# Attention over causal heads on 8 cores: scoring two steps in a row in the second half

## The chip, the cores and the metric

The kernel runs on 8 NeuronCores of one Trainium2 chip, four to a die. Each core takes one sequence of 512 tokens of width 128 and works through the whole layer alone; the weights are the same on all. The metric is the device time in microseconds (us) of the slowest core. The engines are TensorE (PE in the rows, PEld its weight loads), VectorE (DVE), ScalarE (ACT), GpSimd (POOL) and SyncE (SP, which issues DMAs here). Each works through its own list of instructions in order and waits on semaphores that others raise.

## The reference, cut to what matters

For each sequence: `x = x + attention(layernorm(x))`, then `x = x + experts(layernorm(x))`. The attention has 16 query heads of width 64, one shared key and value head, rotary positions and a causal mask:

```python
q = apply_rope(pos, (x @ Wq) heads) * DIM_HEAD ** -0.5     # 16 heads x 64
k = apply_rope(pos, x @ Wk);  v = x @ Wv                    # one head
sim = where(causal, -max, q @ k.T);  sim = sim - max(sim)
out = (softmax(sim) @ v, heads side by side) @ Wo
```

The second half of the layer routes every token to 2 of 8 experts, which share a gated network of width 512 and differ by low-rank updates of rank 16.

## The kernel before, in words

Tokens stand in four tiles of 128. The attention runs in 8 rounds (`ROUNDS`), numbered 0 to 7: rounds 0 to 3 are the first half of the queries (tiles 0 and 1), rounds 4 to 7 the second half (tiles 2 and 3). A round takes four heads. It has four steps (`ROUND_STEPS`), numbered 0 to 3: steps 0 and 1 are the first tile of the half with two heads each, steps 2 and 3 the second tile. Step n of all 32 belongs to round n // 4. In the second half a step of tile 2 sees 3 tiles of keys (384 columns for each head), a step of tile 3 sees 4 (512 columns).

A step passes through these helpers:

- `score(n)` (TensorE, lines 1081 and 1083): four matmuls, for each of two heads one with the high and one with the low part of the keys. In the second half the two heads lie in two PSUM banks, 0 and 1 for even steps, 2 and 3 for odd ones, so it waits until the maxima of step n - 2 are done.
- `row_max(n)` (VectorE, line 557): one instruction for each head adds the mask, copies the scores to `probs` and takes the row maximum. It waits for `score(n)`.
- `exponents(n)` (ScalarE, line 886): one exponential for each head, in place, with the row sums.
- `turn_probs(n)` (TensorE, line 1095): transposes the probabilities, 6 or 8 blocks of 128x128, into PSUM. In the second half all steps use the same two banks, 4 and 5, so it waits until `copy_turned(n - 1)` has emptied them; in the first half two banks take turns.
- `copy_turned(n)` (ScalarE, line 895): copies them from PSUM to `probs_T`.
- `mix_values(r, p)` (TensorE, line 1111): multiplies the probabilities of a whole round with the values, for head pair p, a round later.

Around them, once a round, TensorE has `project_queries(r + 1)` (line 1032), `transpose_queries(r + 1)` (line 1063) and `project_heads(r - 2)` (line 1121). VectorE scales the projected queries (`scale_queries`, line 498), GpSimd rotates them (`rotate`, line 323) for `transpose_queries`, and ScalarE and VectorE split the turned queries into a high and a low part (`high_queries`, line 870, and `split_queries`). `scale_heads` (VectorE) multiplies the mixed heads by the inverse row sums, which `flip_inverse` sends through a DMA to memory and back.

The order on each engine is written out by hand in a loop over n. On TensorE, in a round of the second half, it is: `score(0)`, `project_queries`, `turn_probs(-2)`, `score(1)`, `project_heads`, `turn_probs(-1)`, `score(2)`, `transpose_queries`, `turn_probs(0)`, `mix_values(0)`, `score(3)`, `turn_probs(1)`, `mix_values(1)`, where steps are counted from the round's first, and -2 and -1 are the last two of the round before. On ScalarE it is: `exponents(0)`, `copy_turned(-2)`, `exponents(1)`, `copy_turned(-1)`, `high_queries`, `copy_turned(0)`, `exponents(2)`, `copy_turned(1)`, `exponents(3)`. The last rounds carry the start of the experts for tiles 0 and 1: at the end of round 6 `turn_normalised(0)`; in round 7, which has no queries left to project, `score_experts(0)` after `turn_probs(-2)`, `rank_inputs(0)` after `score(2)`, `turn_masks(0)` at the end. ScalarE's `copy_logits(0)` stands in round 7 between `copy_turned(-2)` and `exponents(1)`, and VectorE's choice of experts (`first_slot(0)` and on) between the maxima of steps 1 and 2.

Of the kernel before, what the change touches and what calls it, by code (L numbers as in the profile page):

```python
# [38 lines left out]
COUPLES = PAIRS // 2  # L39
ROUNDS = HALVES * COUPLES  # L40
ROUND_STEPS = HT * 2
# [49 lines left out]
def layer(nc, x_dram, first_w_dram, wq_dram, wo_dram, gate_dram, down_drams, rope_dram, inv_dram, out_dram):  # L91
    with ExitStack() as ctx:
# [319 lines left out]
        def _(dve):  # L412
# [135 lines left out]
            def row_max(n):  # L548
                r, s, l, p, i = step_of(n)
                dve.wait_ge(scores_ready, n + 1)  # L550
                if n == 0:
                    dve.wait_ge(mask_ready, 2)
                wait_reuse(dve, probs_turned, n - ROUND_STEPS + 1)
                wait_reuse(dve, exp_done, 2 * (n - ROUND_STEPS + 1))

                for h in range(2):
                    nc.vector.tensor_tensor_reduce(  # L557
                        out=probs[s][:, h, 0:(i + 1) * P], in0=scores(n)[:, h, 0:(i + 1) * P],
                        in1=mask[:, S - (i + 1) * P:], scale=-1.0, scalar=3e38, op0=ALU.add, op1=ALU.min,
                        accum_out=neg_max[:, s, h:h + 1]).then_inc(max_ready, 1)  # L560
# [179 lines left out]
            for n in range(STEPS):  # L740
                r, s, l, p, i = step_of(n)
                if s == 0 and r >= 2:
                    scale_heads(r - 2)
                row_max(n)
                if n > 0:
                    row_reciprocal(n - 1)
                if s == 0 and r >= 1:
                    flip_inverse(r - 1)
                if s == 0 and 1 <= r < ROUNDS - 1:
                    scale_queries(r + 1)  # L750
                if s == 1 and r >= 2:
                    add_to_x(r - 2)
                if s == 2 and 1 <= r < ROUNDS - 1:
                    split_queries(r + 1)
                if n == 0:
                    rotate_first_half(1)
                if n == 2:
                    split_queries(1)
                if n == 3:
                    split_keys(1)  # L760

                if r == COUPLES + 1 and s == 2:
                    row_stats(1, tiles(0))
                    variances(1, tiles(0))
                    guard_variances(1, tiles(0))
                if r == COUPLES + 1 and s == 3:
                    refine_roots(1, tiles(0), 3)
                    normalise(tiles(0))
                if r == COUPLES + 3 and s == 0:
                    split_tokens(0)  # L770
                if r == COUPLES + 3 and s == 1:
                    first_slot(0)
                    first_best(0, 0)
                    other_experts(0)
                if r == COUPLES + 3 and s == 2:
                    second_slot(0)
                    first_best(0, 1)
                    widen_masks(0)
                if r == COUPLES + 3 and s == 3:
                    split_ranks(0)  # L780
# [240 lines left out]
        def _(pe):  # L1021
# [6 lines left out]
            def project_queries(r):  # L1028
                a, c = divmod(r, COUPLES)
                for l in range(HT):  # L1030
                    i = HT * a + l
                    last = nc.tensor.matmul(projected[r][:, l * 2 * P:(l + 1) * 2 * P], xnT[:, i * P:(i + 1) * P],  # L1032
                                            wq[c], start=True, stop=True)
                last.then_inc(q_in_psum, 1)
# [33 lines left out]
            def score(n):  # L1068

                r, s, l, p, i = step_of(n)  # L1070


                wait_reuse(pe, max_ready, 2 * (n - (2 if r < COUPLES else 1)))
                if n == COUPLES * ROUND_STEPS:
                    pe.wait_ge(k_ready, 2)
                together = r < COUPLES
                for h in range(2):
                    q = q_split[r % 2][:, h, s * P:(s + 1) * P]
                    out = scores(n)[:, h, 0:seen_keys(i)]

                    nc.tensor.matmul(out, q, k_hi[:, 0:seen_keys(i)], start=h == 0 or not together, stop=False,  # L1081
                                     skip_group_check=True)
                    last = nc.tensor.matmul(out, q, k_lo[:, 0:seen_keys(i)], start=False, stop=h == 1 or not together,  # L1083
                                            skip_group_check=True)
                last.then_inc(scores_ready, 1)

            def turn_probs(m):
                r, s, l, p, i = step_of(m)
                pe.wait_ge(exp_done, 2 * m + 2)


                wait_reuse(pe, probs_T_ready, m - 1 if r < COUPLES else m)
                for h in range(2):
                    for j in range(i + 1):
                        last = nc.tensor.transpose(turned(m)[:, h, j * P:(j + 1) * P],  # L1095
                                                   probs[s][:, h, j * P:(j + 1) * P], ident[:, :])
                last.then_inc(probs_turned, 1)
# [19 lines left out]
            def project_heads(r):  # L1117
                pe.wait_ge(heads_T_ready, r + 1)
                for l in range(HT):
                    for p in range(2):  # L1120
                        last = nc.tensor.matmul(mixed[:, l * P:(l + 1) * P],  # L1121
                                                heads_T[:, (p * HT + l) * P:(p * HT + l + 1) * P],
                                                wo[:, 2 * (r % COUPLES) + p, :], start=(p == 0), stop=(p == 1))
                last.then_inc(wo_done, 1)
# [13 lines left out]
            def score_experts(a):  # L1138
                pe.wait_ge(gate_loaded, 16)

                pe.wait_ge(x2_high, a + 1)
                for l in range(HT):
                    i = HT * a + l
                    last = nc.tensor.matmul(logits_ps[a][:, l * E:(l + 1) * E], x2T[:, i * P:(i + 1) * P],
                                            gate_w[:, :], start=True, stop=True)
                last.then_inc(scored, 1)
# [9 lines left out]
            def rank_inputs(a):  # L1156

                pe.wait_ge(w_split, 2)
                pe.wait_ge(x2_ready, a + 1)

                if a == 0:
                    pe.wait_ge(logits_ready, 1)
                else:
                    pe.wait_ge(mask_T_ready, 1)
                for m, n in enumerate(("a_gate", "a_up")):
                    product(z_ps[m], n, 0, x2_hi[:, half(a)], x2_lo[:, half(a)], True, True).then_inc(z_in_psum, 1)
# [108 lines left out]
            fill(QUERIES_FILL)  # L1275
            pe.wait_ge(k_ready, 1)
            pe.wait_ge(q_ready, 1)
            for n in range(STEPS):
                r, s, l, p, i = step_of(n)
                if s == 0 and r >= 1:  # L1280
                    pe.wait_ge(q_ready, r + 2)
                if n == 2:

                    pe.wait_ge(q_ready, 2)

                    pe.wait_ge(late_q_copied, 1)
                score(n)
                if n == 1:
                    transpose_queries(1)
                if n == 3:  # L1290
                    turn_keys(1)
                if r == 1 and s == 0:
                    pe.wait_ge(wq_loaded[1], 16)
                if s == 0 and 1 <= r < ROUNDS - 1:
                    project_queries(r + 1)
                if s == 1 and r >= 2:
                    project_heads(r - 2)
                if s == 2 and 1 <= r < ROUNDS - 1:
                    transpose_queries(r + 1)
                if r == COUPLES + 3 and s == 2:  # L1300
                    rank_inputs(0)
                if n >= 2:
                    turn_probs(n - 2)
                if n == ROUND_STEPS + 2:
                    pe.wait_ge(wo_loaded, 16)

                    pe.wait_ge(late_k_copied, 1)
                    pe.wait_ge(v_ready, 2)
                if s == 2 and r >= 1:
                    mix_values(r - 1, 0)  # L1310
                if s == 3 and r >= 1:
                    mix_values(r - 1, 1)

                if r == COUPLES + 2 and s == 3:
                    turn_normalised(0)
                if r == COUPLES + 3 and s == 0:
                    score_experts(0)
                if r == COUPLES + 3 and s == 3:
                    turn_masks(0)


            turn_probs(STEPS - 2)
            project_heads(ROUNDS - 2)
# [113 lines left out]
```

## Time and profile before

| what | value |
|---|---|
| runs | 137.61, 139.51 and 138.35 us; median 138.35 us |
| profiled execution | 137.22 us |
| its span on core 2, the slowest | 135.4 us (133.6 to 135.4 us over the cores) |
| TensorE matmuls busy | 125.1 us |
| VectorE busy | 98.1 us |
| ScalarE busy | 88.2 us |
| GpSimd busy | 39.3 us |

The span is what the profiler sees between the first and the last instruction of a core; the profiled execution's own time holds 1.8 us more around it. Rounds 4 to 7 take from 43.35 to 91.43 us of the span. Matmuls are pipelined: a row's duration includes the time in which the next matmul is already streaming, so the cost of a group of matmuls on TensorE is the distance from its start to the start of the next group.

### The profile page before, as it was taken

How to read it: one execution, taken by the hardware profiler on the slowest of the kernel's cores; microseconds unless marked ns; L12 is line 12 of the kernel's file. 1: busy time of each engine (PE TensorE's matmuls, PEld its weight loads, DVE VectorE, ACT ScalarE, POOL GpSimd, SP SyncE). 2: the span in 40 equal slices, each digit the busy share in tenths (PEclk: the TensorE clock that was granted, in tenths of full speed). 3: DMA queues.
4: the chain of work that ended last, by engine and by line, in shares of the span. 5: the costliest groups of instructions: out<-in, count | busy, mean ns of one | idle time of the engine just before them, and what ended most of it. 6: DMA issues, size and time to landing. Idle time of an engine off the chain costs nothing.

```text
span 135.4 us, 2823 instructions; the slowest of 8 cores (133.6 to 135.4 us)
## 1 busy us (share of the span) xinstructions
PE 125.1 (92%) x900; PEld 106.5 (79%) x900; DVE 98.1 (72%) x363; ACT 88.2 (65%) x241; POOL 39.3 (29%) x69
## 2 busy tenths in 40 slices
PE   6798667799999999999999999999999999999990
PEld 6587556587887967987797798779699998999880
DVE  0858899596987987968996567866156997369832
ACT  3205997896969799987699789689315751088010
POOL 5426912306053180081049600000812000720000
PEclk9999999999999999999999999999999999999999
DMA  3999300201102020020003000200300000000001
GB/s 96 182 291 322 125 5 6 79 2 34 44 6 78 1 66 17 6 63 15 0 1 80 5 0 5 76 5 1 78 0 5 0 0 0 0 5 0 22 19 39
DMA packets 9198, 6.01 MB, mean 44 GB/s; under 512 B 1248, under 2 KB 8288, under 8 KB 9184
## 3 DMA queue, kind: packets, MB, share of 16 engines
q1 hardware_dynamic: 8624, 5.45, 14.6%
q10 hardware_dynamic: 560, 0.39, 0.9%
q8 instruction: 7, 0.11, 0.3%
q14 instruction: 7, 0.06, 0.2%
HBM read 5.54 MB, written 0.29 MB: 43 GB/s over the span
## 4 chain that ended last, share of the span: by engine, by line
PE 68%; ACT 10%; DVE 6%; issue 4%; POOL 4%; DMA 4%; SPq 0%; DVEq 0%; ACTq 0%
PE psum L1111 13%; PE psum L1095 10%; PE psum L1152 8%; PE psum L1153 7%; PE psum L1154 7%; PE psum L1081 6%; ACT probs L886 6%; PE psum L1083 5%; DMA first_w<-in_first_w 4%; PE psum L1121 3%; PE psum L1063 3%; PE psum L1032 3%; DVE q_sin L498 2%; POOL q_rot L323 2%; ACT probs_T L895 2%
## 5 line engine op out<-in xcount | busy, mean ns | idle before, releaser
L886 ACT ACTIVATE probs<-probs,neg_max 128x128 f32<-128x128 f32 (+3 forms) x64 | 35.2, 555 | 5.3 <-DVE neg_max L557 5.3
L557 DVE CUSTOM_DVE_ANT_0 probs<-psum,mask 128x128 f32<-128x128 f32 (+3 forms) x64 | 28.8, 487 | 9.3 <-PE psum L1083 8.8
L895 ACT ACTIVATE probs_T<-psum 128x256 f32<-128x256 f32 (+3 forms) x32 | 22.2, 695 | 4.2 <-PE psum L1095 4.0
L1081 PE MATMUL psum<-k_hi,q_split 128*128 128x256 f32 (+2 forms) x64 | 22.8, 368 | 1.8 <-DVE q_split L517 1.2
L1095 PE MATMUL psum<-ident,probs 128*128 128x128 f32 x160 | 22.8, 273 | 0.4 <-ACT probs_T L895 0.3
L1111 PE MATMUL psum<-probs_T,v 128*64 128x256 f32 (+1 forms) x192 | 20.6, 352 | 0.0
L1095 PEld LDWEIGHTS psum<-ident,probs 128*128 128x128 f32 x160 | 18.6, 141 | 2.3 <-issue 1.1
L1083 PE MATMUL psum<-k_lo,q_split 128*128 128x256 f32 (+2 forms) x64 | 19.9, 322 | 0.0
L1111 PEld LDWEIGHTS psum<-probs_T,v 128*64 128x64 f32 x192 | 12.4, 136 | 7.1 <-issue 2.0
L1081 PEld LDWEIGHTS psum<-k_hi,q_split 128*128 128x128 f32 x64 | 12.0, 188 | 4.6 <-issue 2.8
L322 POOL TENSOR_TENSOR q_rot<-q_cos,q_sin 128x256 f32<-128x256 f32 x6 | 4.4, 729 | 34.1 <-DVE q_sin L498 34.1
L1083 PEld LDWEIGHTS psum<-k_lo,q_split 128*128 128x128 f32 x64 | 12.1, 189 | 0.3
L886 ACT ACTIVATION_READ_ACCUMULATOR probs<-probs,neg_max 128x1 f32 x64 | 12.2, 191 | 0.0
L402 POOL TENSOR_TENSOR zm_hi<-mask_T,z_hi 128x256 fp32r<-128x256 f32 x4 | 2.9, 732 | 30.8 <-DVE zm_lo L676 30.8
L932 ACT ACTIVATE gated<-psum 128x256 f32<-128x256 f32 x16 | 6.0, 384 | 7.0 <-PE psum L1154 6.7
L684 DVE TENSOR_TENSOR hidden<-gated,psum 128x256 f32<-128x256 f32 x16 | 6.6, 418 | 3.6 <-ACT gated L932 3.6
L589 DVE TENSOR_TENSOR heads_T<-psum,inv_wide 128x512 f32<-128x512 f32 x8 | 5.5, 683 | 4.6 <-PE psum L1111 4.6
L1121 PE MATMUL psum<-wo,heads_T 128*128 128x128 f32 x64 | 8.4, 274 | 0.0
L1121 PEld LDWEIGHTS psum<-wo,heads_T 128*128 128x128 f32 x64 | 8.0, 191 | 0.0
L1063 PE MATMUL psum<-ident,q_rot 128*128 128x128 f32 x32 | 5.1, 283 | 2.8 <-POOL q_rot L323 2.3
L949 ACT ACTIVATE yT<-psum 128x256 f32<-128x256 f32 (+1 forms) x3 | 1.3, 453 | 9.8 <-PE psum L1154 9.8
L1063 PEld LDWEIGHTS psum<-ident,q_rot 128*128 128x128 f32 x32 | 3.5, 141 | 4.5 <-POOL q_rot L323 3.6
(174 smaller groups left out, 280.9 us busy)
## 6 DMA issues: line engine op xcount, KB each, us to landing
inv_wide<-inverses SPq DMA_DIRECT2D x16, 128.0 KB, 3.2
wo<-in_wo SPq DMA_DIRECT2D x1, 512.0 KB, 8.3
inverses<-inv_turned SPq DMA_DIRECT2D x32, 1.0 KB
late_wq<-in_late_wq SPq DMA_DIRECT2D x1, 256.0 KB, 6.3
w_gate<-in_w_gate SPq DMA_DIRECT2D x1, 256.0 KB, 9.0
w_up<-in_w_up SPq DMA_DIRECT2D x1, 256.0 KB, 8.5
b_gate<-in_b_gate SPq DMA_DIRECT2D x1, 256.0 KB, 8.7
b_up<-in_b_up SPq DMA_DIRECT2D x1, 256.0 KB, 8.8
```

The source lines that it names most:

```text
L557: nc.vector.tensor_tensor_reduce(out=probs[s][:, h, 0:(i + 1) * P], in0=scores(n)[:, h, 0:(i + 1) * P], in1=mask[:, S - (i + 1) * P:], sca ...
L886: nc.scalar.activation(at, at, ACT.Exp, bias=neg_max[:, s, h:h + 1], scale=-1.0, accum_out=row_sum[:, s, h:h + 1]).then_inc(exp_done, 1)
L895: nc.scalar.activation(probs_T[r % 2][:, 2 * p:2 * p + 2, 0:i + 1, l * P:(l + 1) * P], turned(m).rearrange("p h (j q) -> p h j q", q=P), A ...
L1063: last = nc.tensor.transpose(out, q_rot[:, 2 * s:2 * s + 2, :].rearrange("p h d -> p (h d)"), ident[:, :])
L1081: nc.tensor.matmul(out, q, k_hi[:, 0:seen_keys(i)], start=h == 0 or not together, stop=False, skip_group_check=True)
L1083: last = nc.tensor.matmul(out, q, k_lo[:, 0:seen_keys(i)], start=False, stop=h == 1 or not together, skip_group_check=True)
L1095: last = nc.tensor.transpose(turned(m)[:, h, j * P:(j + 1) * P], probs[s][:, h, j * P:(j + 1) * P], ident[:, :])
L1111: last = nc.tensor.matmul(mixed[h * DH:(h + 1) * DH, p * HS + lo:(p + 1) * HS], v[:, j, :], probs_T[r % 2][:, 2 * p + h, j, lo:HS], start= ...
L1121: last = nc.tensor.matmul(mixed[:, l * P:(l + 1) * P], heads_T[:, (p * HT + l) * P:(p * HT + l + 1) * P], wo[:, 2 * (r % COUPLES) + p, :], ...
L1152: nc.tensor.matmul(out, w_hi[n][:, at], hi, start=start, stop=False, **more)
L1153: nc.tensor.matmul(out, w_hi[n][:, at], lo, start=False, stop=False, **more)
L1154: return nc.tensor.matmul(out, w_lo[n][:, at], hi, start=False, stop=stop, **more)
```

## The change

On TensorE rounds 4 to 7 get a loop of their own over rounds. A round's order becomes: `score(0)`, `score(1)`, `project_queries`, `turn_probs(-2)`, `project_heads`, `turn_probs(-1)`, `score(2)`, `score(3)`, `transpose_queries`, `turn_probs(0)`, `mix_values(0)`, `turn_probs(1)`, `mix_values(1)`. In round 7 `score_experts(0)` now stands after `turn_probs(-1)`, and `rank_inputs(0)` after `score(3)`. On VectorE `row_max` of steps 1 and 3 moves ahead to follow that of steps 0 and 2; what stood between them (`row_reciprocal`, `flip_inverse`, `scale_queries`, `split_queries`, `split_tokens` and others) comes after both. ScalarE, GpSimd and SyncE keep their order. All instructions, shapes, buffers and waits stay the same.

```diff
@@ -741,7 +741,11 @@
-                row_max(n)
+                if r < COUPLES:
+                    row_max(n)
+                elif s % 2 == 0:
+                    row_max(n)
+                    row_max(n + 1)
                 if n > 0:
                     row_reciprocal(n - 1)
@@ -1275,7 +1279,7 @@
-            for n in range(STEPS):
+            for n in range(COUPLES * ROUND_STEPS):
...
-                if s == 0 and 1 <= r < ROUNDS - 1:
+                if s == 0 and r >= 1:
                     project_queries(r + 1)
                 if s == 1 and r >= 2:
                     project_heads(r - 2)
-                if s == 2 and 1 <= r < ROUNDS - 1:
+                if s == 2 and r >= 1:
                     transpose_queries(r + 1)
-                if r == COUPLES + 3 and s == 2:
-                    rank_inputs(0)
...
-                if r == COUPLES + 2 and s == 3:
+
+            for r in range(COUPLES, ROUNDS):
+                n = ROUND_STEPS * r
+                pe.wait_ge(q_ready, r + 2)
+                score(n)
+                score(n + 1)
+                if r < ROUNDS - 1:
+                    project_queries(r + 1)
+                turn_probs(n - 2)
+                project_heads(r - 2)
+                turn_probs(n - 1)
+                if r == COUPLES + 3:
+                    score_experts(0)
+                score(n + 2)
+                score(n + 3)
+                if r < ROUNDS - 1:
+                    transpose_queries(r + 1)
+                if r == COUPLES + 3:
+                    rank_inputs(0)
+                turn_probs(n)
+                mix_values(r - 1, 0)
+                turn_probs(n + 1)
+                mix_values(r - 1, 1)
+                if r == COUPLES + 2:
                     turn_normalised(0)
-                if r == COUPLES + 3 and s == 0:
-                    score_experts(0)
-                if r == COUPLES + 3 and s == 3:
+                if r == COUPLES + 3:
                     turn_masks(0)
```

## Rows read from the trace of the kernel before

A row of a windows view has the stretch and its length, then for PE, PEld, DVE, ACT and POOL the busy time and the count of instructions, then the granted TensorE clock (1.00 is full speed), the DMA share and GB/s. A row of a timeline has start and duration, engine, line, operation, tiles written and read, shapes, the count of instructions merged in it, and in brackets idle time before it and what ended that.

**Rows 1.** Windows of rounds 4, 5-6, 7 and an early stretch; columns told below the heading.

```profile
43.35:53.57 10.22, 9.93 (x70) 7.97 (x68) 8.87 (x30) 8.80 (x23) 3.26 (x4) 1.00 0.10 28
53.57:78.53 24.96, 24.96 (x189) 20.33 (x187) 19.38 (x67) 21.17 (x48) 10.87 (x13) 1.00 0.09 23
78.53:91.43 12.90, 12.75 (x101) 10.60 (x100) 9.88 (x42) 10.39 (x28) 0.00 (x0) 1.00 0.08 23
16.00:20.00 4.00, 2.75 (x22) 2.52 (x23) 3.28 (x15) 3.95 (x17) 1.27 (x2) 1.00 0.07 23
```

**Rows 2.** Timeline of TensorE, round 6.

```profile
65.97 0.44 PE L1081 MATMUL psum<-k_hi,q_split 128*128 128x384 f32 x1
...
66.77 1.03 PE L1032 MATMUL psum<-late_wq,xnT 128*128 128x256 f32 x4
67.63 1.04 PE L1095 MATMUL psum<-ident,probs 128*128 128x128 f32 x8
68.42 0.42 PE L1081 MATMUL psum<-k_hi,q_split 128*128 128x384 f32 x1
...
69.20 1.05 PE L1121 MATMUL psum<-wo,heads_T 128*128 128x128 f32 x8
70.09 1.04 PE L1095 MATMUL psum<-ident,probs 128*128 128x128 f32 x8
70.88 0.47 PE L1081 MATMUL psum<-k_hi,q_split 128*128 128x512 f32 x1
...
71.89 0.60 PE L1063 MATMUL psum<-ident,q_rot 128*128 128x128 f32 x4
72.45 0.85 PE L1095 MATMUL psum<-ident,probs 128*128 128x128 f32 x6
...
74.89 0.50 PE L1081 MATMUL psum<-k_hi,q_split 128*128 128x512 f32 x1
```

**Rows 3.** Timeline of TensorE, round 7.

```profile
80.19 0.51 PE L1144 MATMUL psum<-gate_w,x2T 128*128 128x8 f32 x4
80.55 0.42 PE L1081 MATMUL psum<-k_hi,q_split 128*128 128x384 f32 x1
...
82.53 1.06 PE L1095 MATMUL psum<-ident,probs 128*128 128x128 f32 x8
...
85.06 0.82 PE L1095 MATMUL psum<-ident,probs 128*128 128x128 f32 x6
```

**Rows 4.** Timeline of ScalarE, round 7.

```profile
81.39 1.00 ACT L895 ACTIVATE probs_T<-psum 128x1024 f32<-128x1024 f32 x1
...
83.63 1.03 ACT L895 ACTIVATE probs_T<-psum 128x1024 f32<-128x1024 f32 x1
```

**Rows 5.** Timeline of ScalarE, round 6.

```profile
67.63 0.62 ACT L886 ACTIVATE probs<-probs,neg_max 128x384 f32<-128x384 f32 x1 [1.00 <-DVE neg_max L557]
...
68.85 1.00 ACT L895 ACTIVATE probs_T<-psum 128x1024 f32<-128x1024 f32 x1
...
72.53 0.59 ACT L870 ACTIVATE q_split<-psum 64x512 fp32r<-64x512 f32 x1 [0.22 <-PE psum L1063]
...
73.76 0.81 ACT L895 ACTIVATE probs_T<-psum 128x768 f32<-128x768 f32 x1
```

**Rows 6.** Timeline of TensorE, round 4.

```profile
48.48 0.65 PE L1063 MATMUL psum<-ident,q_rot 128*128 128x128 f32 x4
49.42 0.84 PE L1095 MATMUL psum<-ident,probs 128*128 128x128 f32 x6 [0.29 <-ACT probs_T L895]
...
50.99 0.50 PE L1081 MATMUL psum<-k_hi,q_split 128*128 128x512 f32 x1
```

**Rows 7.** Timelines of VectorE and GpSimd, round 6.

```profile
66.97 0.56 DVE L557 CUSTOM_DVE_ANT_0 probs<-psum,mask 128x384 f32<-128x384 f32 x1
...
70.29 0.72 POOL L323 TENSOR_TENSOR q_rot<-q_cos,q_sin 128x256 f32<-128x256 f32 x1
```

**Rows 8.** Windows of core 1, an early stretch.

```profile
5.00:10.00 5.00, 3.62 (x14) 2.98 (x15) 3.59 (x17) 0.45 (x2) 2.23 (x6) 0.76 0.92 273
```

## The prediction

> **What bounds the kernel now.** I read the page's busy shares first: they stand in the table above, and TensorE leads. A mean says little about the stretch that is edited, so the second view cuts it by rounds [rows 1]. Rounds 5 and 6 take 24.96 us and TensorE is busy in all of it; round 7 leaves 0.15 us uncovered in 12.90, round 4 0.29 us in 10.22. ScalarE and VectorE are at 77 to 87%. So in this stretch the order of TensorE's list sets the time, and a new order can gain only the few tenths that are idle or lost between groups. It can lose wherever something is no longer ready when TensorE reaches it. The third view is TensorE's timeline of one round [rows 2], where a group costs the distance to the next start: `score(0)` 0.80, `project_queries` 0.86, `turn_probs(-2)` 0.79, `score(1)` 0.78, `project_heads` 0.89, `turn_probs(-1)` 0.79, `score(2)` 1.01, `transpose_queries` 0.56, `turn_probs(0)` with `mix_values(0)` 2.44.
>
> **What grouping the scores saves.** No instruction is removed, so the only saving is in the seams. Rows of eight and of four transposes last 1.04 and 0.60 us, so an interval is 0.11 and eight are 0.88; yet the score behind eight starts after 0.79 [rows 2]. It begins 0.09 us early, and what it seems to lose to its lead-in the transposes have gained: no time lies between them. A score behind `mix_values` moves to one behind a score, and a transposition moves behind `mix_values`. I take 0.05 us a round as gain, 0.2 in all, with 0 and 0.4 (0.1 a round) as bounds.
>
> **What the new order makes late: rounds 5 and 6.** `turn_probs` of all steps shares one pair of banks, so `turn_probs(-1)` waits for `copy_turned(-2)`. The hand-over has two parts. From the start of eight transposes to the start of the copy it takes 1.10 us (82.53 to 83.63, with ScalarE waiting), and from the start of that copy to the next transposes 1.14 us (81.39 to 82.53, with TensorE waiting) [rows 3, 4]: 2.24 us in all. Before, TensorE fills that time with 0.79 of transposes, 0.78 of `score(1)` and 0.89 of `project_heads`, 2.46 us, and never waits [rows 2]. The change takes `score(1)` out from between. What is left is 0.88 + 0.89 = 1.77 us, so TensorE waits 2.24 - 1.77 = 0.47 us in each of these rounds. ScalarE isn't the cause: `exponents(0)` is done 2.88 us after the round's start (68.85 against 65.97), while the transposes can be copied only at 0.80 + 0.78 + 0.86 + 1.10 = 3.54 us [rows 2, 5]; the copy starts then. The score in front of `mix_values(0)` also goes, so `turn_probs(1)` and `copy_turned(0)` come closer. From the start of `transpose_queries`: `high_queries` at 0.64, `copy_turned(0)` 1.23 later at 1.87, the next transposes 0.95 after that (0.81 for this smaller copy and the 0.14 by which the other one's row stands short of the transposes), at 2.82; TensorE arrives at 0.56 + 2.44 = 3.00 [rows 2, 5]. That is covered by 0.18 us. **Two rounds: +0.94 us.**
>
> **Round 4.** It mixes the last round of the first half, so `mix_values` is short: `turn_probs(0)` and `mix_values(0)` together are 1.57 us (49.42 to 50.99) [rows 6]. `turn_probs(-1)` belongs to the first half, with a bank of its own, and does not wait. Now `turn_probs(0)` starts 6.07 us into the round, behind a wait for `copy_turned(-1)`. In the new order `score(3)` stands before it: `transpose_queries` starts at about 6.1 us (5.13 before, from 48.48, plus 1.0 of a score) [rows 6], and `turn_probs(0)` at 6.66, when the copy is long done; the old wait goes. But `turn_probs(1)` can start only 2.82 us after `transpose_queries`, at 8.92, where TensorE would arrive at 6.66 + 1.57 = 8.23. It waits 0.69 us. Then transposes and mixing, another 1.57 us, end the round at 10.49 against 10.22 [rows 1]. **+0.25 us.**
>
> **Round 7.** It has no queries to project. `turn_probs(-1)` already waits here for the copy, which comes right behind `exponents(0)`; that chain (scores, maxima, exponentials, copy) does not see TensorE's order, so `turn_probs(-1)` stays at 4.00 us into the round (82.53) [rows 3]. What moves is what TensorE did before it: `score_experts(0)`, 0.36 us (80.19 to 80.55), now follows it instead of lying in the time before [rows 3]. With `score(1)` still ahead of the wait, the round gets longer by **+0.36 us**, if nothing behind it is late. That has to be checked, as `copy_logits(0)` stands on ScalarE ahead of `exponents(1)` and now waits for `score_experts(0)`. Transposes at 4.00, experts' scores from 4.88, done 0.51 later; the logits copied by 5.5; `exponents(1)` 1.22 us (as 67.63 to 68.85), 6.7; `copy_turned(-1)` and its 1.14 us [rows 3 to 5]: `turn_probs(0)` may start at 7.86. TensorE arrives at 4.00 + 2.53 (82.53 to 85.06) + 0.36 + 1.0 for the score that comes ahead of it [rows 2, 3], at 7.89. The two meet with nothing to spare. VectorE's choice of experts waits for the same logits, and the maxima of steps 2 and 3 queue behind it; no later score needs them, and `exponents(2)` comes only after `copy_turned(0)`.
>
> **VectorE's moves.** `scale_queries`, `flip_inverse` and the rest come one step's maxima later, about 0.97 us (two of 0.56, the second beginning 0.08 before the first's row ends) [rows 7]. GpSimd would then end the rotation at 70.29 + 0.73 + 0.97 = 71.99, 6.0 us into the round; `transpose_queries` is reached at 5.92 + 1.0 + 0.4 = 7.3 us (71.89, a score more, the wait) [rows 2, 7]. It is covered by 1.3 us, and in round 4 it is even. The inverses on SyncE's queue leave 0.97 us later and are used a round, some 12 us, later; if that cover were gone, `scale_heads` and the next maxima would be late by the whole 0.97.
>
> **Sum.** 0.25 + 0.94 + 0.36 - 0.2 = +1.35 us. The profiled execution took 137.22 us, so 138.6; that execution lies 1.1 us under the median of the three runs, 138.35. Against the median I forecast **139.7 us**, 1.0% slower. Bounds: if the 0.14 us at the end of each copy weren't paid, and the seams gave their 0.4, the sum is 0.7; if the seams give nothing and the even points of rounds 4 and 7 each cost 0.3, it is 2.15.
>
> **Rivals.** (1) Not slower: the copies are in time and the waits that the trace shows go. That takes 0.38 us from round 4 (0.56 of `transpose_queries` from 48.48, against 49.42) and 0.31 from round 7 (80.55 and 0.78 and 0.89, against 82.53) and 0.2 of seams [rows 2, 3, 6]: 0.9 us less, 137.5. It decides where the hand-over fits into 1.77 us; for it speaks that TensorE otherwise has no hole in rounds 5 and 6 [rows 1], against it that both parts of the 2.24 us were read where an engine waited on exactly this [rows 3, 4]. (2) Slower by more: the experts' choice in round 7 becomes the bound. `copy_logits`, `exponents(1)` and `copy_turned(-1)` hang on one another, and the chain meets TensorE at 7.86 against 7.89 us; if the maxima behind the choice hold `exponents(2)` and the masks too, one more step's exponentials, 1.22 us, are added: 140.9 to 141. For it speaks the missing slack; against it that each link was read with its wait included. (3) The clock. In the early stretch TensorE was busy 2.75 of 4.00 us, far less than it will be in these rounds, and the granted clock stayed at 1.00, which is 2.4 GHz [rows 1]; core 1 shows a mean of 0.76 in one stretch of 5 us, part of it at 1.2 GHz [rows 8]. One such stretch costs 0.24 x 5 = 1.2 us, one in each of four rounds 4.8 us: 144.5. The Trainium skill, in "TensorE: Matmul & The Clock Gate", section "A second HAM failure mode: psum-queue depth-cycling", speaks against this change: a kernel that cycles through PSUM banks and leaves TensorE briefly idle between groups had its clock fall and rise again and again. By that rule the new wait in every round would bring the lower clock back; the early stretch does not agree with it. (4) That the change does nothing: both lists are fixed orders, so I give it no chance of its own.
>
> **How the numbers follow.** Forecast 0.70, rival 1 0.14, rival 2 0.10, the clock 0.04, others 0.02. A difference of 2% (2.8 us) is about what a measurement of this kernel can tell from no change. Forecast and rival 1 lie within it but for the scatter of the runs (1.9 us among three): faster 0.02; slower takes half of rival 2, the clock and 0.04 of the forecast, 0.13; the same 0.85. The range runs from rival 1, less a little scatter, to rival 2 with the same: 137.1 to 141.4.
>
> **What would show it.** In rounds 5 and 6 after the change: a hole of about 0.47 us on TensorE before the second group of transposes, ended by `probs_T` of line 895, and rounds longer by 0.4 us. In round 4 the 0.29 us hole is gone and one before `turn_probs(1)` is there. In round 7 `turn_probs(-1)` starts 4.0 us into the round and `turn_masks` 0.36 us later than now. If rounds 5 and 6 show no hole, the forecast is wrong at the hand-over; if round 7 grows by over 1 us, at the experts' chain.

## The result, and the profile after

The changed kernel took a median of 140.59 us in four runs (139.82 to 141.48) against 138.48 us for the kernel before (137.61 to 139.51): the medians lie 1.5% apart, and the ratio on record is 1.0195, with a 95% interval of 1.0149 to 1.0242. In a second set, five runs against fifteen, the ratio was 1.0117 (1.0064 to 1.0169). Slow runs, in which the cores of one die were slower than the others or which took over 1.5% more than the fastest of their kernel, are left out of the ratios. The change makes the kernel slower, by 1 to 2%.

The trace says where, and more sharply than the runs. The windows of the changed kernel are the same stretches as [rows 1] showed of before: round 4, rounds 5 and 6, and round 7 up to the transposes behind its masks. The columns are those of [rows 1].

```profile
44.34:54.88 10.54, 9.77 (x70) 8.00 (x68) 8.90 (x30) 8.53 (x23) 3.27 (x4) 1.00 0.11 27
54.88:80.74 25.86, 24.92 (x189) 20.39 (x187) 19.39 (x66) 21.01 (x48) 10.90 (x13) 1.00 0.08 22
80.74:94.03 13.29, 12.71 (x101) 10.63 (x101) 9.98 (x42) 10.19 (x27) 0.00 (x0) 1.00 0.07 21
```

Rounds 5 and 6 were filled by TensorE to the last hundredth; now 25.86 us hold 24.92 of work. Matmuls, clock and the other engines' work are as before. Round by round, from each first score to the next round's, and round 7 to the start of its masks, which leaves out the last 0.50 us of its window:

| kernel | round 4 | round 5 | round 6 | round 7 | sum |
|---|---|---|---|---|---|
| before | 10.22 | 12.40 | 12.56 | 12.40 | 47.58 |
| changed | 10.54 | 12.67 | 13.19 | 12.79 | 49.19 |

All eight cores show these lengths within some hundredths, before and after. The sum grew by 1.61 us; from the masks to the end both kernels take 44.4 us. The two profiled spans differ by 2.6 us, 138.0 against 135.4; the other 0.99 lies ahead of round 4 (44.34 against 43.35), where the orders are the same. TensorE's timeline of the changed kernel has the holes, in the order of rounds 4, 5, 6 and 7; in brackets stands the idle time before the row and what ended it.

```profile
53.31 0.85 PE L1099 MATMUL psum<-ident,probs 128*128 128x128 f32 x6 [0.77 <-ACT probs_T L899]
...
57.24 1.04 PE L1099 MATMUL psum<-ident,probs 128*128 128x128 f32 x8
58.12 1.06 PE L1125 MATMUL psum<-wo,heads_T 128*128 128x128 f32 x8
59.48 1.06 PE L1099 MATMUL psum<-ident,probs 128*128 128x128 f32 x8 [0.31 <-ACT probs_T L899]
...
72.47 1.06 PE L1099 MATMUL psum<-ident,probs 128*128 128x128 f32 x8 [0.63 <-ACT probs_T L899]
...
84.74 1.06 PE L1099 MATMUL psum<-ident,probs 128*128 128x128 f32 x8 [0.57 <-ACT probs_T L899]
85.64 0.51 PE L1148 MATMUL psum<-gate_w,x2T 128*128 128x8 f32 x4
```

Every hole is in front of `turn_probs`, and every one was ended by `copy_turned`. In rounds 5 to 7 it is step -1, with only `project_heads` between the two groups of transposes. The bracket counts less than is lost: in round 5 `project_heads` starts at 58.12 and costs 0.89 us, so TensorE is ready at 59.01 and begins at 59.48, 0.47 us later. The bracket says 0.31, as the row's duration reaches past the point at which another matmul could have started. The copy that it waited for, on ScalarE:

```profile
58.32 1.02 ACT L899 ACTIVATE probs_T<-psum 128x1024 f32<-128x1024 f32 x1 [0.44 <-PE psum L1099]
```

Round 6's hole is 0.32 us deeper than round 5's. ScalarE's and VectorE's timelines of the changed kernel show why.

```profile
67.43 0.16 DVE L474 TENSOR_TENSOR norm_tmp<-norm_tmp 128x2 f32<-128x2 f32 x1 [0.81 <-POOL norm_tmp L313]
...
68.85 0.69 DVE L589 TENSOR_TENSOR heads_T<-psum,inv_wide 128x512 f32<-128x512 f32 x1
```

```profile
70.11 0.62 ACT L890 ACTIVATE probs<-probs,neg_max 128x384 f32<-128x384 f32 x1 [1.68 <-DVE neg_max L557]
...
71.32 1.00 ACT L899 ACTIVATE probs_T<-psum 128x1024 f32<-128x1024 f32 x1
```

The second normalisation stands in round 5 on VectorE. In the new order its statistics come after two maxima instead of one, VectorE waits 0.81 us for GpSimd's root, and `scale_heads` begins 1.30 us into round 6 (68.85 against 67.55). The maxima, exponentials and copy follow it: `exponents(0)` starts 2.56 us into the round, where it was 1.66 before (67.63 against 65.97) [rows 2, 5].

### The profile page after: what moved, and what is told of

It reads as the page before. It is cut to its first block, busy times and chain, and to the rows that moved or that the text cites. A ratio compares the mean times of both kernels' runs of the same rounds, so it can differ in the third digit from the quotient of the medians.

```text
span 138.0 us, 2823 instructions; the slowest of 8 cores (135.3 to 138.0 us)
## 1 busy us (share of the span) xinstructions
PE 125.3 (91%) x900; PEld 107.1 (78%) x900; DVE 98.3 (71%) x363; ACT 87.9 (64%) x241; POOL 39.4 (29%) x69
## 4 chain that ended last, share of the span: by engine, by line
PE 62%; ACT 13%; DMA 7%; DVE 7%; issue 5%; POOL 2%; SPq 2%; ACTq 0%; DVEq 0%
PE psum L1115 9%; PE psum L1099 8%; PE psum L1156 7%; PE psum L1158 7%; PE psum L1157 7%; ACT probs L890 7%; PE psum L1085 5%; ACT probs_T L899 5%; PE psum L1087 4%; DMA first_w<-in_first_w 3%; PE psum L1036 3%; DMA inv_wide<-inverses 3%; DVE probs L557 3%; PE psum L1067 3%; PE psum L1125 2%
## 5 line engine op out<-in xcount | busy, mean ns | idle before, releaser
L557 DVE CUSTOM_DVE_ANT_0 probs<-psum,mask 128x128 f32<-128x128 f32 (+3 forms) x64 | 28.1, 486 | 5.0 <-PE psum L1087 4.6
L1085 PE MATMUL psum<-k_hi,q_split 128*128 128x256 f32 (+2 forms) x64 | 22.0, 356 | 1.8 <-DVE q_split L517 1.2
L874 ACT ACTIVATE q_split<-psum 64x512 fp32r<-64x512 f32 x7 | 4.1, 592 | 5.8 <-PE psum L1067 5.8
```

The lines of the kernel that those rows point to most:

```text
L557: nc.vector.tensor_tensor_reduce(out=probs[s][:, h, 0:(i + 1) * P], in0=scores(n)[:, h, 0:(i + 1) * P], in1=mask[:, S - (i + 1) * P:], sca ...
```

## The experiments

The theory: the loss is made of four things. Two scores in a row take `score(1)` out of the hand-over of the two shared banks (rounds 5 and 6); a copy comes late in round 4; the late normalisation deepens round 6; the experts' scores moved behind a wait in round 7. The rivals: VectorE's two maxima in a row make everything late; grouping the scores costs by itself; the experts' choice bounds round 7. All edits are shown against the changed kernel. The rounds were measured as in the table above. The first six edits ran once each, so they are judged by the rounds of that one run's trace, which agree over its cores, and not by its time.

**TensorE's order alone.**

```diff
-                if r < COUPLES:
-                    row_max(n)
-                elif s % 2 == 0:
-                    row_max(n)
-                    row_max(n + 1)
+                row_max(n)
```

> TensorE's new order, VectorE's old one. Rounds 4 to 7 (each from its first score to the next round's; round 7 to its masks) took 10.22, 12.40, 12.56 and 12.40 us before and 10.54, 12.67, 13.19 and 12.79 after the change. Theory: round 5 loses to the hand-over of the two shared banks, which VectorE's order does not touch, so it stays at 12.67; only round 6 falls, to about 12.9, as the second normalisation then ends some 0.4 us sooner against the round's start; round 7 stays at 12.8. Sum 48.8 against 49.19. Rival: VectorE's two maxima in a row make the exponentials and copies late; then round 5 returns to 12.4 or less and the sum to about 47.8.

Measured: 10.41, 12.68, 12.90 and 12.80 us, 48.79 in all. Round 5 did not move; VectorE's order is not what makes TensorE wait there. It costs 0.4 us of the 1.61, 0.13 in round 4 and 0.29 in round 6; the share of round 4 was not expected.

**The statistics one step earlier.**

```diff
-                if r == COUPLES + 1 and s == 2:
+                if r == COUPLES + 1 and s == 1:
                     row_stats(1, tiles(0))
                     variances(1, tiles(0))
                     guard_variances(1, tiles(0))
```

> The changed kernel with the statistics of the second normalisation moved from step 2 of round 5 to step 1, where VectorE idled 1.72 us. Theory: round 6 lost 0.63 us, of which about 0.3 because the normalisation delayed the scaling of the heads and with it the maxima, exponentials and copy; so round 6 falls from 13.19 to about 12.87 and the other rounds stay within 0.05. Rival: the excess of round 6 is the experts' transposes or the clock; then it stays at 13.2.

Measured: round 6 took 12.86 to 12.90 us over the cores, the others 10.55 (10.93 on one core), 12.69 and 12.80. TensorE's row of step -1 in round 6 of this kernel:

```profile
71.90 1.06 PE L1099 MATMUL psum<-ident,probs 128*128 128x128 f32 x8 [0.31 <-ACT probs_T L899]
```

The hole is the 0.31 of round 5 again. So 0.3 us of round 6 were the normalisation's, and the rest is the hand-over.

**The transposes ahead of the queries' projection.**

```diff
                 score(n)
                 score(n + 1)
+                turn_probs(n - 2)
                 if r < ROUNDS - 1:
                     project_queries(r + 1)
-                turn_probs(n - 2)
                 project_heads(r - 2)
                 turn_probs(n - 1)
```

> The changed kernel with one exchange on TensorE: the transposes of step -2 ahead of the projection of the queries, so that 0.86 us more lie between the two groups of transposes; the scores stay two in a row. Theory: the wait of 0.46 us before the second group goes in round 5, 12.67 to about 12.2, which is less than the 12.40 of before; round 6, bound by late maxima, falls little (13.1 to 13.2); round 4 stays or gains 0.1 to 0.2 as the projection ends later; round 7 stays at 12.8. Rival: the two scores in a row themselves cost the time (banks of the scores freed late); then round 5 stays at 12.6 to 12.7.

Measured: 10.54, 12.17, 13.19 and 12.79 us on most cores. Round 5 of this kernel on TensorE:

```profile
55.87 1.03 PE L1099 MATMUL psum<-ident,probs 128*128 128x128 f32 x8
...
58.50 1.04 PE L1099 MATMUL psum<-ident,probs 128*128 128x128 f32 x8
```

From transposes to transposes there are now 2.63 us of work, more than the 2.24 of the hand-over, and the hole is gone. Both pairs of scores are still in a row, and the round is 0.23 us shorter than before the change. Grouping has no price of its own; it has a gain. Round 6 stays at 13.19, since the late exponentials hold its copy whatever TensorE does.

**The experts' scores ahead of the wait.**

```diff
-                project_heads(r - 2)
-                turn_probs(n - 1)
                 if r == COUPLES + 3:
                     score_experts(0)
+                project_heads(r - 2)
+                turn_probs(n - 1)
```

> The changed kernel with the experts' scores of round 7 ahead of the heads' projection, in the time in which TensorE waits for the copy anyway. Theory: round 7 falls from 12.79 by the 0.36 us of these matmuls to about 12.43; rounds 4 to 6 stay within 0.05. Rival: round 7 is bound by the experts' choice on VectorE and ScalarE; then it falls by more, by up to the 1.6 us that ScalarE waited for the logits.

Measured: round 7 took 12.35 us, the others 10.55, 12.67 and 13.19. It fell by 0.44, the 0.36 us of the matmuls and 0.08 more: a score starts 0.82 us after the transposes ahead of it, where the experts' scores started 0.90 after (84.74 to 85.64). ScalarE's wait for the logits, 1.59 us in the changed kernel, had cost TensorE next to nothing:

```profile
86.19 0.18 ACT L911 ACTIVATE logits<-psum 128x16 f32<-128x16 f32 x1 [1.59 <-PE psum L1148]
...
87.47 1.01 ACT L899 ACTIVATE probs_T<-psum 128x1024 f32<-128x1024 f32 x1
```

This view is ScalarE's timeline of the changed kernel's round 7. The copy of step -1 starts at 87.47, and 1.15 us later, at 88.62, the next transposes may go; TensorE started them at 88.64, 0.12 us after the start of the last matmul ahead of them.

**The first pair alone.** TensorE scores steps 0 and 1 in a row, step 3 again behind `mix_values(0)`; VectorE reduces only steps 0 and 1 in a row.

```diff
                 score(n + 2)
-                score(n + 3)
...
                 mix_values(r - 1, 0)
+                score(n + 3)
                 turn_probs(n + 1)
```

> Only steps 0 and 1 are scored and reduced in a row; steps 2 and 3 as before the change. Rounds 4 to 7 took 10.22, 12.40, 12.56, 12.40 us before and 10.54, 12.67, 13.19, 12.79 after the change. Theory: the wait for the shared banks belongs to this pair, so round 5 keeps it, 12.7; round 4 loses its late wait before step 1's transposes but waits for the rotated queries, 10.7; round 6 about 12.95; in round 7 the next transposes are reached 0.9 us earlier than the experts' logits, exponentials and copy allow, so the experts' chain becomes the bound, 13.7. Sum 50.1. Rival: the pair of steps 2 and 3 is what costs; then rounds 4 to 6 are as before, 35.2 together.

Measured: 10.70, 12.76, 12.96 and 13.77 us, 50.2 in all. Here the rival of the experts' chain is what happens. Round 7 of this kernel begins at 81.00; TensorE's last matmul ahead of `turn_probs(0)`, and those transposes:

```profile
87.86 0.28 PE L1158 MATMUL psum<-x_hi,a_up_lo 128*128 128x256 f32 x1
88.89 0.85 PE L1099 MATMUL psum<-ident,probs 128*128 128x128 f32 x6 [0.75 <-ACT probs_T L899]
```

The transposes start 7.89 us into the round, the time at which the chain of logits, exponentials and copy allows them; TensorE was there 0.9 us sooner, as `score(3)` no longer stood before them. Round 4's 10.70 comes from a wait of 0.83 us for the rotated queries, which VectorE's first pair of maxima delays.

**The second pair alone.** Steps 0 and 1 and the experts' scores stand as before the change; steps 2 and 3 are scored and reduced in a row.

```diff
                 score(n)
-                score(n + 1)
                 if r < ROUNDS - 1:
                     project_queries(r + 1)
                 turn_probs(n - 2)
+                if r == COUPLES + 3:
+                    score_experts(0)
+                score(n + 1)
                 project_heads(r - 2)
                 turn_probs(n - 1)
-                if r == COUPLES + 3:
-                    score_experts(0)
```

> Only steps 2 and 3 are scored and reduced in a row; steps 0 and 1, and the experts' scores, as before the change. Theory: round 5 is faster than before, 12.2, as nothing is taken from between the transposes of steps -2 and -1 and a score behind a score starts sooner; round 4 keeps its late wait, 10.45; round 6 keeps the late normalisation, 13.1; round 7 12.35. Sum 48.1 against 47.58 before. Rival: the second pair holds the wait; then round 5 is 12.6 to 12.7 here too.

Measured: 10.39, 12.17, 13.19 and 12.35 us, 48.1 in all. The hand-over's wait belongs to the first pair; the whole gain of grouping, 0.23 us in round 5, to the second.

**Both pairs, with what was late moved.** Round 4 runs in the old order on both engines. In rounds 5 to 7 the moves of the second, third and fourth experiment are made together, and in round 7 `score(2)` stands ahead of `turn_probs(-1)`, in its wait; this last move was not tried alone.

```diff
                 score(n)
+                if r == COUPLES:
+                    project_queries(r + 1)
+                    turn_probs(n - 2)
                 score(n + 1)
-                if r < ROUNDS - 1:
-                    project_queries(r + 1)
-                turn_probs(n - 2)
+                if r > COUPLES:
+                    turn_probs(n - 2)
+                    if r < ROUNDS - 1:
+                        project_queries(r + 1)
+                if r == COUPLES + 3:
+                    score_experts(0)
                 project_heads(r - 2)
+                if r == COUPLES + 3:
+                    score(n + 2)
                 turn_probs(n - 1)
-                if r == COUPLES + 3:
-                    score_experts(0)
-                score(n + 2)
-                score(n + 3)
+                if r < COUPLES + 3:
+                    score(n + 2)
+                if r > COUPLES:
+                    score(n + 3)
...
                 mix_values(r - 1, 0)
+                if r == COUPLES:
+                    score(n + 3)
                 turn_probs(n + 1)
```

> Two steps in a row are kept in rounds 5 to 7, and what the runs so far showed late is moved: round 4 in the old order, the transposes of step -2 ahead of the queries' projection, the statistics one step earlier, the experts' scores ahead of the heads' projection, and in round 7 the scores of step 2 ahead of the transposes of step -1. Theory: each wait goes: 10.22, 12.2, 12.38 and 12.05 us, 46.85 in all, 0.7 us under before; a ratio of about 0.995. Rival: grouping has a price of its own that the moves only hide; then the sum stays above 47.6 and the ratio over 1.

Measured: 10.22, 12.18, 12.36 and 12.00 us, 46.8 in all, 0.8 us under before and 2.4 under the changed kernel. The windows of rounds 5, 6 and 7 of this kernel:

```profile
54.03:66.20 12.17, 12.17 (x95) 10.09 (x93) 10.69 (x39) 10.60 (x25) 3.92 (x5) 1.00 0.08 23
66.20:78.56 12.36, 12.36 (x97) 10.28 (x95) 9.07 (x30) 10.14 (x25) 6.92 (x8) 1.00 0.09 24
78.56:91.05 12.49, 12.49 (x101) 10.52 (x101) 9.98 (x42) 10.20 (x27) 0.00 (x0) 1.00 0.08 22
```

Rounds 5 to 7 are full of TensorE's work again, and shorter than before. The ten runs had a ratio of 0.9971 to the kernel before, with an interval of 0.9932 to 1.0011: the 0.6% that the rounds say lies inside it, and so does no change.

**The change once more.** The same kernel, in five rounds beside the kernel before.

> The changed kernel once more, beside the kernel before on one chip. The rounds of the second half say +1.6 us, a ratio of about 1.012; the first four runs gave 1.0195. Theory: the rest is scatter of the stretch ahead of round 3, which the change does not touch, and the ratio comes nearer to 1.012. Rival: something outside the four rounds is slower as well; then the ratio stays at 1.018 or more, and the other stretches show it.

Measured: rounds of 10.54, 12.69, 13.18 and 12.80 us and a ratio of 1.0117 (1.0064 to 1.0169), which is the 1.61 us of the rounds over 138. The intervals of the two sets overlap, and the rounds account for 1.012; that the rest of the 1.0195 is scatter ahead of round 4 fits this, and is not shown run by run.

## Why the prediction was right, and where it was not

The forecast was 139.7 us, 1.35 us over before, mostly from waits on the copies of the transposed probabilities. The first set's median, 140.59 us, lies 0.9 us above it and within the range, the second set's, 139.63 us, beside it; the rounds gave 1.61 us. By its steps:

| step | forecast | measured |
|---|---|---|
| round 4, a new wait against the old one | +0.25 | +0.32 with its seams |
| rounds 5 and 6, hand-over of the shared banks | +0.47 each | 0.47 in round 5's rows |
| late normalisation in round 6 | none | +0.3 |
| round 7, the experts' scores behind the wait | +0.36 | +0.39 with its seams |
| seams | -0.05 in each round | -0.20 in round 5, -0.16 in round 6 |

- **The hand-over** was right in place and size. In round 5 the copy begins 1.08 us after its transposes and the next transposes 1.16 us after that: 2.24 us, as [rows 3, 4] gave from round 7 of before. The rounds did not grow by the 0.4 us each that was named as its sign, but by 0.27 and 0.63, for the two reasons below. The Trainium skill, in "Perfetto Trace Analysis", section "Optimization Strategy", says that the same gap coming back again and again on the engine that should be saturated can mean that there are too few buffers in SBUF or PSUM for the next tile. The trace agrees, with a hole before the same group in three rounds, each ended by the copy out of the one pair of banks; a second pair was not tried.
- **"ScalarE isn't the cause"** failed in round 6. The step took `exponents(0)` as done 2.88 us into the round, as before the change, and let that stand for both rounds; in round 6 it was done at 3.77 (71.32 against 67.55). The list of VectorE's moves then counted what was delayed for the queries and the inverses, but not the normalisation, which the same edit pushes behind one more step's maxima. With its 0.3 us at the right place the rest of round 6 is the hand-over, as the second experiment showed.
- **The seams** were mis-sized: 0.05 us a round was taken, with 0.1 as the most, and round 5 of the sixth experiment gained 0.23. Two main parts of it are in the rows; smaller ones go both ways, as `turn_probs(1)` behind `mix_values` takes 0.06 more than behind a score. A second score in a row takes 0.92 us (61.31 to 62.23 in the changed kernel) where the one behind `mix_values` took 1.03 before. And `transpose_queries` to `turn_probs(0)` takes 0.44 us (62.23 to 62.67) where it took 0.56 [rows 2]. That 0.12 was a wait that no bracket shows: before the change the copy of step -1 started at 71.30, and the transposes came 1.15 us later, at 72.45, the distance at which they follow a copy where TensorE is seen to wait (1.14 to 1.16). So "busy in all of it" [rows 1] was read wrongly as leaving no wait in rounds 5 and 6. The two parts are read from rows and were not tried apart. Over rounds 5 and 6 the seams gave 0.26 more than was taken, against the 0.3 of the late normalisation; the two misses nearly cancel, which is why the sum came closer than its parts. In rounds 4 and 7 no such gain is seen: they came out 0.12 and 0.08 over their terms, 0.20 of the 0.26 us by which the sum fell short.
- **Round 4** went as forecast in its waits on copies: the old one is gone, and `turn_probs(1)` starts 8.97 us into the round (53.31 against 44.34), where 8.92 was expected. The rotated queries, called even there, were 0.1 us late: with VectorE's old order, in the first experiment, the round was 0.13 shorter, and `transpose_queries` came 0.23 us after the start of the last matmul ahead of it instead of 0.32.
- **Round 7** was forecast as a tie between TensorE at 7.89 us and the experts' chain at 7.86. It was one: the transposes started 7.90 us into the round (88.64 against 80.74). The fifth experiment brought TensorE there 0.9 us sooner and it waited until 7.89, so the chain had been read to a few hundredths.
- **The rivals.** The clock did not fall: the granted clock is 1.00 in all rounds of the changed kernel, with a hole in each. By the rule of the Trainium skill in "TensorE: Matmul & The Clock Gate", section "A second HAM failure mode: psum-queue depth-cycling", the holes would have brought the lower clock; no run here shows it. That the waits would go did not happen, though a further exchange makes it happen (third and seventh experiments).

## What to carry to other kernels

Before two groups of work on one engine are put side by side, look at what they were keeping apart: two users of one buffer with a hand-over longer than what is left between them make the engine wait, each time round, by the difference. Read the hand-over from a place where the engines really waited on it, both halves, and then check every round that differs from the one you read, in what each queue carries along. Where a new order looks good for one seam, keep it and put other independent work into the hand-over instead of undoing it; here that left the rounds 0.8 us shorter than before, which the ratio of the runs can't tell from no change.

## What the runs showed that was not expected

An engine that a view shows as busy to the last hundredth can still hold a wait. The row of four transposes before `turn_probs(0)` lasted 0.60 us while the next group could have started after 0.44, so 0.12 us of waiting lay under it without a bracket; likewise 0.47 us lost showed as 0.31. The copy ahead of those transposes [rows 2], in ScalarE's timeline of the kernel before:

```profile
71.30 1.00 ACT L895 ACTIVATE probs_T<-psum 128x1024 f32<-128x1024 f32 x1
```

The same two groups in round 5 of the changed kernel, where the copy is long done:

```profile
62.23 0.60 PE L1067 MATMUL psum<-ident,q_rot 128*128 128x128 f32 x4
62.67 0.82 PE L1099 MATMUL psum<-ident,probs 128*128 128x128 f32 x6
```

The runs scatter, 137.0 to 138.8 us among fifteen of the kernel before. In the traces, one execution of each kernel on eight cores, this is not in the edited rounds, which repeat within 0.05 us on nearly all cores of a kernel. It lies ahead of them: the first score starts 12.6 to 14.7 us into the span, and round 2 takes 7.8 to 9.4 us, by core and execution. Of the changed kernel's slowest core, where round 2 took 9.13 us, the waits between 25 and 37 us:

```profile
DVE heads_T L589 <- DMA inv_wide<-inverses: 1.4, 1, 1.4
PE psum L1067 <- POOL q_rot L323: 1.3, 1, 1.3
```

VectorE waited 1.4 us for a transfer of the inverses to land, and through the queues of VectorE and GpSimd TensorE lost 1.3 us: GpSimd's wait for the scaled queries is 7.0 us there, against 5.6 in the same stretch of the kernel before, which has no such wait for the transfer. The slowest of eight such draws sets the time, so a difference of 1% between two kernels is read better from the lengths of the rounds than from four runs. Why that transfer lands late on some cores was not tried.
